# Three changes of order in a six-layer kernel: a state-space stage whose preparation of the next chunk stands one state earlier, expert results added while later experts still run, and attention B begun with half of the tokens

## The diff under test

- In the state-space stage every piece of the preparation stands one state earlier (transposes, projections, convolution, the splits, the exponential and the logarithm, GpSimd's `excess` and `less`), and so do the previous chunk's output projection and its addition to X. Left where they are: VectorE's `deltas` and GpSimd's `inputs` (state 14), the gate, and GpSimd's norms.
- In both expert stages the first half's results (four of eight pieces) are loaded and added in the steps of the second half's jobs, one add or one piece's statistics in a step. In V the first half of the output is stored there too.
- In U the moments of the first 16 tiles are made and attention B's buffers are cleared within the last jobs. `yb` is moved so that attention B's buffers don't overlap it. B begins after the last job; the other four pieces are loaded meanwhile, and added at the end of B's steps 0 to 7, and their moments follow in steps 8 to 10. B's first 13 steps are unrolled instead of 3.

```diff
 MASKED = -float(2 ** 100)
-NORMS = ("A", "F0", "F1", "U", "B", "C", "V")
+NORMS = ("A", "F0", "F1", "U", "B0", "B1", "C", "V")
 TOP = 30.0
...
             ysb = sb("ysb", [P, NYS, D], stack=w)
+            beside_pT = sb("beside_pT", [P, 2192], stack=w)
             yb = sb("yb", [P, 4, 2, YT, D], stack=w)
...
+        def half_variance(dve, ts):
+            variance(dve, lambda k: stats[:, ts, k], lambda k: nt[:, k, ts], mean[:, ts], s("var_ready"))
+
+        def half_root(act, ts, tag):
+            act.wait_ge(s("var_ready"), NORMS.index(tag) + 1)
+            nc.scalar.activation(nt[:, 1, ts], nt[:, 0, ts], ACT.Sqrt).then_inc(s("root_ready"), 1)
+
+        def half_correct(dve, ts, tag):
+            dve.wait_ge(s("root_ready"), NORMS.index(tag) + 1)
+            correct_root(dve, lambda k: nt[:, k, ts], rstd[:, ts])
+            dve.drain()
+
         def moments_vector(dve, tag):
...
         LAST = TILES - 1
-
+        BODY = YC + 5
+        FIRST, SECOND = slice(0, TB), slice(TB, TILES)
+        experts_u = {}
...
                     return
-                if a == "B":
-                    sync_first(sp)
                 with sp.Fori(0, (TILES - 2) // 2) as i:
...
             def vector(dve):
-                if a != "A":
+                if own:
                     clear(dve)
...
                     dve.drain()
+                    if a == "B" and isinstance(t, int) and t >= 0:
+                        c, k = divmod(t, 2)
+                        if c < YC // 2:
+                            experts_u["piece"](dve, YC // 2 + c, k)
+                        if t == YC:
+                            half_variance(dve, SECOND)
+                        if t == YC + 2:
+                            half_correct(dve, SECOND, "B1")
                     if a == "A" and isinstance(t, int) and t == LAST - 1:
...
-                if a != "A":
+                if own:
                     moments_vector(dve, a)
...
                     nc.vector.tensor_copy(kb[:, 0, :], keybias[:, 0:BPT])
-                steps(dve, step, LAST)
+                steps(dve, step, LAST, BODY if a == "B" else 3)
                 residual(LAST)
...
                         values_out(t + 2, p)
+                    if a == "B" and isinstance(t, int) and t == YC + 1:
+                        half_root(act, SECOND, "B1")
                     if a == "A" and isinstance(t, int) and t == LAST:
...
                 values_out(0)
-                steps(act, step, LAST)
+                if a == "B":
+                    experts_u["stores_landed"](act)
+                steps(act, step, LAST, BODY if a == "B" else 3)
...
-                table = {1: [(False, turn)],
-                         2: [(False, lambda c, q: project(c, q, (0, 1)))],
-                         3: [(False, lambda c, q: project(c, q, (2, 3)))],
-                         4: [(False, sres_free), (True, lambda c, q: project_out(c, q, (0, 1)))],
-                         5: [(True, lambda c, q: project_out(c, q, (2, 3))), conv((1, 0))],
-                         6: [conv((1, 1), (1, 2))], 7: [conv((1, 3), (0, 0))], 8: [conv((0, 1), (0, 2))],
-                         9: [conv((0, 3))], 10: [(False, project_x)], 11: [(False, project_dt)]}
+                table = {0: [(False, turn)],
+                         1: [(False, lambda c, q: project(c, q, (0, 1)))],
+                         2: [(False, lambda c, q: project(c, q, (2, 3)))],
+                         3: [(False, sres_free), (True, lambda c, q: project_out(c, q, (0, 1)))],
+                         4: [(True, lambda c, q: project_out(c, q, (2, 3))), conv((1, 0))],
+                         5: [conv((1, 1), (1, 2))], 6: [conv((1, 3), (0, 0))], 7: [conv((0, 1), (0, 2))],
+                         8: [conv((0, 3))], 9: [(False, project_x)], 10: [(False, project_dt)]}
...
-                front = ((1, evacuate), (2, x_in), (3, res), (9, x_conv), (10, d_raw), (11, split), (12, exponential),
-                         (13, logarithm))
+                front = ((0, evacuate), (1, x_in), (2, res), (8, x_conv), (9, d_raw), (10, split), (11, exponential),
+                         (12, logarithm))
                 table = {}
...
-                front = ((11, clip), (14, deltas))
+                front = ((10, clip), (14, deltas))
                 table = {}
...
                 table[LAG - 1] = [(True, gate)]
-                table[5] = [(True, finish)]
+                table[4] = [(True, finish)]
...
-                front = ((10, split1), (11, split2), (13, excess), (13, less), (14, inputs))
+                front = ((9, split1), (10, split2), (12, excess), (13, less), (14, inputs))
                 table = {}
...
+
+        def put_out(sp, c):
+            sp.wait_ge(s("ex_yb_used"), YC + c + 1)
+            sp.dma_start(out[c * YT * P:(c + 1) * YT * P, :].rearrange("(t p) d -> p t d", p=P),
+                         X[:, c * YT:(c + 1) * YT, :]).then_inc(s("out_done"), 16)
...
                     base[f"yb_in{q}"] = 16 * 2 * YC // 4
+            GATHER = NTB + NIN
+            NORM_AT = GATHER + 2 + (K + 1) * YC // 2
             B_T, B_UP, B_DN, B_LG, B_RK = (0, 1), (2, 3, 4, 5), (6, 7), (2, 3), (4, 5)
+
+            def stores_landed(eng, tiles):
+                for p in range(NYS):
+                    eng.wait_ge(Z[f"st{p}"], base[f"st{p}"] + 16 * tiles // NYS)
+
+            def add_up(dve, c, k):
+
+                x = X[:, c * YT:(c + 1) * YT, :]
+                if k == 0:
+                    dve.wait_ge(Z[f"yb_in{c % 4}"], base[f"yb_in{c % 4}"] + 16 * K * (c // 4 + 1))
+                last = nc.vector.tensor_tensor(x, x, yb[:, c % 4, k, :, :], ALU.add)
+                if k == K - 1:
+                    last.then_inc(Z["yb_used"], 1)
+
+            def statistics(c):
+                if K == 2:
+                    for t in range(c * YT, (c + 1) * YT):
+                        take_stats(X, t)
+
+            def piece(dve, c, k):
+                add_up(dve, c, k)
+                dve.drain()
+                if k == K - 1:
+                    statistics(c)
...
                         zero_rows(1, j - NTB // 2)
-                rows_there(1)
-                for j in range(NTB, NT):
-                    load(j, j % NIN)
-
-                for p in range(NYS):
-                    sp.wait_ge(Z[f"st{p}"], base[f"st{p}"] + 16 * NT // NYS)
-                for c in range(YC):
+                def gather(c):
                     if c >= 4:
...
                                      ).then_inc(Z[f"yb_in{c % 4}"], 16)
+
+                rows_there(1)
+                for j in range(NTB, NT):
+                    load(j, j % NIN)
+                    if j == GATHER:
+                        stores_landed(sp, NTB)
+                    if GATHER <= j < GATHER + YC // 2:
+                        gather(j - GATHER)
+                    if m == "V" and NT - YC // 2 <= j:
+                        put_out(sp, j - NT + YC // 2)
+
+                if m == "U":
+                    phases[4]["sync_first"](sp)
+                stores_landed(sp, NT)
+                for c in range(YC // 2, YC):
+                    gather(c)
...
                         activate(j, q)
+                    if m == "U" and j == NORM_AT + 2:
+                        half_root(act, FIRST, "B0")
...
                         bias_down(j - 2, (q - 2) % NIN)
+                    c, part = divmod(j - GATHER - 2, K + 1)
+                    if 0 <= c < YC // 2:
+                        dve.drain()
+                        if part < K:
+                            add_up(dve, c, part)
+                        else:
+                            statistics(c)
+                    if m == "U" and j == NORM_AT:
+                        half_variance(dve, FIRST)
+                    if m == "U" and j == NORM_AT + 4:
+                        half_correct(dve, FIRST, "B0")
+                    if m == "U" and j == NORM_AT + 6:
+                        phases[4]["clear"](dve)
...
-                for c in range(YC):
-                    x = X[:, c * YT:(c + 1) * YT, :]
-                    dve.wait_ge(Z[f"yb_in{c % 4}"], base[f"yb_in{c % 4}"] + 16 * K * (c // 4 + 1))
-                    last = nc.vector.tensor_tensor(x, x, yb[:, c % 4, 0, :, :], ALU.add)
-                    if K == 2:
-                        dve.drain()
-                        last = nc.vector.tensor_tensor(x, x, yb[:, c % 4, 1, :, :], ALU.add)
-                    last.then_inc(Z["yb_used"], 1)
-                    if K == 2:
-                        dve.drain()
-                        for t in range(c * YT, (c + 1) * YT):
-                            take_stats(X, t)
+                if m == "V":
+                    for c in range(YC // 2, YC):
+                        piece(dve, c, 0)
                 dve.drain()
...
         feed["ahead"].update(states)
-        phases = [attention("A"), feed, states, experts("U"), attention("B"), attention("C"), experts("V")]
+        experts_u.update(experts("U"))
```

(13 more changed lines are left out.)

## The computation

```python
x = x + _L0_xattn_ref(_layernorm(x), ctx_1024, ...)   # attention A, 16 heads, and a feed-forward
x = x + _L0_attn_ref(_layernorm(x), ...)              # state-space layer (16 states)
x = x + _L0_ffn_ref(_layernorm(x), ...)               # experts U: 8 experts, the best 2 for each token
x = x + _L1_xattn_ref(_layernorm(x), ctx_1024, ...)   # attention B
x = x + _L1_attn_ref(_layernorm(x), ...)              # attention C, within the sequence
x = x + _L1_ffn_ref(_layernorm(x), ...)               # experts V: 8 experts, the best 1
```

## The kernel as it stood

| | |
|---|---|
| time, median of 3 | 1965.59 us |
| profiled execution: time / span | 1963.5 us / 1961.7 us |
| granted TensorE clock, mean of the span | 0.918 |
| TensorE (PE) busy | 1626.6 us, 83% |
| VectorE (DVE) busy | 1290.5 us, 66% |
| ScalarE (ACT) busy | 977.0 us, 50% |
| GpSimd (POOL) busy | 811.4 us, 41% |
| state-space stage, one chunk | 68.3 us (from 701.16 to 769.44 us, the same GpSimd instruction in two chunks) |

### Profiler output for the unedited kernel

How to read it: one execution, slowest core, us unless ns; L and a number is a source line. 1 busy time by engine, 2 the same in 40 slices (tenths; PEclk the granted TensorE clock), 3 DMA queues, 4 the chain that set the end, 5 groups by cost and what they waited for, 6 DMA issues and landing times.

```text
span 1961.7 us, 55959 instructions
## 1 busy us (share of the span) xinstructions
PE 1626.6 (83%) x20443; PEld 1085.4 (55%) x20475; DVE 1290.5 (66%) x2784; ACT 977.0 (50%) x2260; POOL 811.4 (41%) x557
## 2 busy tenths in 40 slices
PE   4999997668778877987755899299999789998595
PEld 3777775433333333432245889266766556666585
DVE  5666665849889988989873444555555556666533
ACT  2555556567677676766323566133433333332363
POOL 0111113636787787777646755011111023221563
PEclk9999998889889989989957999699999989997798
DMA  5000030000000000000012322300000300000224
GB/s 140 15 16 16 13 108 1 1 1 1 1 1 1 1 0 1 0 0 1 0 39 66 92 59 57 99 16 16 13 13 20 95 2 0 0 0 7 69 73 117
DMA packets 91586, 57.26 MB, mean 29 GB/s; under 512 B 15880, under 2 KB 85379, under 8 KB 91456
## 3 DMA queue, kind: packets, MB, share of 16 engines
q1 hardware_dynamic: 80128, 40.87, 8.0%
q0 software_dynamic: 7168, 12.71, 2.0%
q10 hardware_dynamic: 4160, 2.10, 0.4%
HBM read 38.71 MB, written 19.01 MB: 29 GB/s over the span
## 4 chain that ended last, share of the span: by engine, by line
PE 63%; issue 9%; DVE 8%; POOL 6%; POOLq 5%; ACT 3%; DMA 3%; DVEq 2%; ACTq 0%; SPq 0%
PE PS L494 7%; PE PS L1215 6%; PE PS L1666 5%; PE PS L1655 5%; PE PS L531 4%; PE PS L499 4%; PE PS L538 3%; PE PS L521 3%; PE PS L1161 2%; PE PS L452 2%; PE PS L548 2%; POOL hC L1480 2%; PE PS L395 2%; PE PS L472 2%; POOL rows_by_expert L1926 2%
## 5 line engine op out<-in xcount | busy, mean ns | idle before, releaser
L843 POOL TENSOR_TENSOR qexp<-qT,mask 128x512 f32<-128x512 f32 (+1 forms) x96 | 127.3, 1326 | 717.2 <-DVE qT L640 457.2
L1480 POOL TENSOR_TENSOR hC<-hs,Cb 128x1024 f32<-128x1024 f32 x128 | 301.8, 2358 | 131.9 <-DVE hs L1402 80.0
L1402 DVE TENSOR_TENSOR_SCAN hs<-dA,PS 128x512 f32<-128x512 f32 x256 | 297.4, 1203 | 1.8 <-POOL hC L1480 1.8
L1215 PE MATMUL PS<-hC,ident 128*128 128x512 f32 x512 | 265.1, 643 | 10.8 <-POOL hC L1480 7.9
L652 DVE TENSOR_REDUCE negm<-PS 128x8 bf16<-128x1024 f32 (+1 forms) x160 | 194.9, 1218 | 55.2 <-PE PS L452 51.2
L803 ACT ACTIVATE pT<-PS 128x512 f32<-128x512 f32 x192 | 107.4, 595 | 163.0 <-PE PS L499 102.9
L1313 ACT ACTIVATE dA<-delta,Aneg 128x504 f32<-128x504 f32 x256 | 167.9, 705 | 28.0 <-DVE delta L1360 27.6
L1395 DVE TENSOR_TENSOR PS<-u,PS 128x512 f32<-128x512 f32 x256 | 163.5, 684 | 13.2 <-PE PS L1227 6.7
L1215 PEld LDWEIGHTS PS<-hC,ident 128*128 128x128 f32 x512 | 102.6, 206 | 121.5 <-issue 100.5
L1666 PE MATMUL PS<-E_W,hT 128*128 x1024 | 139.9, 280 | 11.8 <-issue 9.5
L494 PE MATMUL PS<-qexp,kT 32*128 32x256 f32 x1024 | 145.0, 400 | 3.8 <-ACT pT L800 1.6
(11 more groups left out here) (281 smaller groups left out, 3338.4 us busy)
## 6 DMA issues: line engine op xcount, KB each, us to landing
xin<-rows_by_expert SPq DMA_DIRECT2D x128, 65.0 KB
ctxb<-in_ctx SPq DMA_DIRECT2D x64, 128.0 KB, 2.1
E_W<-in_ffn_W SPq DMA_DIRECT2D x32, 256.0 KB, 5.4
yb<-rows_by_token_U SPq DMA_DIRECT2D x16, 256.0 KB, 4.7
rows_by_expert<-zrows SPq DMA_DIRECT2D x32, 65.0 KB
X<-in_x ACTq DMA_DIRECT2D x4, 512.0 KB, 6.7
yb<-rows_by_token_V SPq DMA_DIRECT2D x8, 256.0 KB, 3.9
out<-X SPq DMA_DIRECT2D x8, 256.0 KB, 4.0
```

Source lines behind the costliest of these rows:

```text
L843: nc.gpsimd.tensor_tensor(qexp[:, p, 0:QN].rearrange("p (b h q) -> p b h q", b=BPT, h=HG), qT[:, p, :].rearrange("p (b q) -> p b q", b=BPT ...
L1215: last = nc.tensor.matmul(PS[:, B_Y[m], :], ident[:], hC[:, n % NX, m, :], start=n == 0, stop=n == DSTATE - 1)
L1402: nc.vector.tensor_tensor_scan(hs[:, n % NH, m, :], dA[:, n % NA, m, :, :].rearrange("p b q -> p (b q)"), PS[:, B_X + m, :], 0.0, ALU.mult ...
L1480: nc.gpsimd.tensor_tensor(hC[:, n % NX, :, :], hs[:, n % NH, :, :], Cb[:, n % 2, :].unsqueeze(1).to_broadcast([P, HALVES, CHUNK]), ALU.mul ...
```

## On the chip

The edit cost 1.6% of the run time.

The changed kernel takes 2000.95 us (median of four runs, 1993.34 to 2002.21) and the kernel before 1966.86 us in the runs compared with it: the ratio is 1.0161, 95% interval 1.0131 to 1.0192. It is slower by 34 us. The profiled execution took 2000.5 us, its span is 1998.6 us.

What follows compares the result with a forecast made beforehand. TensorE's wait was taken to end last in two of three touched stretches. 1965.6 - 31 + 6 - 4.3 + 24 = 1960 us, set at 1958 as the clock may fall less than assumed; range 1936 to 1978.

Steps and rivals of the forecast that it cites:

- The shift costs 24 us: State-space stage: with the preparation one state earlier, some 3.5 us are lost at each of 7 chunk boundaries, 24 us.
- TensorE waits for the norms in state 0, 3.5 us at each of 7 boundaries: State-space stage: transposes waiting for GpSimd's norms now precede state 14's sum and state 1's broadcast; norms' end to state 2: 10.5 us for 5.9.
- VectorE's wait for sp_w goes: State-space stage: VectorE's 3.9 us wait goes, but GpSimd works without a gap, so the stretch to the norms' end shortens about 1 us.
- 31 us ahead of attention B go: Before attention B: with the first half ready, the first transpose needs only the last expert job's end; about 31 us of 33.6 go.
- 6 us of the moved work stay exposed: Expert jobs and B's first steps: 16 adds, 32 statistics and two moments land on VectorE, mostly hidden; 6 us exposed.
- 4.3 us at the end: Kernel's tail: four of the eight last adds and four stores leave it, saving 4.3 us.

## Afterwards

### Why the prediction was wrong

It said 1958 us, range 1936 to 1978, faster; the kernel took 2000.95 us, 34 us more than before.

**The main cause of the measured time** is ScalarE's piece `res` (the silu of the residual half), moved from behind state 3 of the state-space stage to behind state 2. It may not run before GpSimd's gated product of the chunk before has read the buffer that it writes, and that product hangs on VectorE's gate, which the change left behind state 1. ScalarE stood still for 3.8 us in each of six chunks in the trace (23.0 us in all, 0.1 us before), then had its two table loads of 1.28 us ahead of it, and the others starved behind it. The kernel before with nothing but the shift took 2026.3 us, and 2027.0 us with the output projection put back behind states 4 and 5; with `res` put back behind state 3 as well it took 1990.1 us and ScalarE's wait was 0.1 us. That is 36.9 us (34.8 us when each is set against the kernel before that ran beside it), more than the whole net loss. That moving `res` costs this is shown; that the wait does it, and not the place of the two table loads, rests on the traces, as no run moved the gate along.

**"The shift costs 24 us": the step that failed.** The shift alone cost 58.5 us (2026.3 for 1967.7 us). The prediction followed only the transposes, the first piece that the shift puts ahead of its input, and put every later piece at nothing. The chain through `res`, 35 to 37 us, makes up the missing 34.5 us.

**"TensorE waits for the norms in state 0, 3.5 us at each of 7 boundaries": right in mechanism and size.** Putting the transposes, the input projections and their evacuations back after `res` gave 19.7 us (1990.1 to 1970.4; 21.8 us against the kernels before beside them). The wait stands at six boundaries and not at seven, as there is no further chunk to prepare at the last: 3.3 to 3.6 us each. From the end of the norms to state 2 the changed kernel took 9.0 to 10.6 us at them, 10.1 us in the mean; 10.5 us were predicted, and 5.9 us stood before. The sum behind the wait took the predicted 3.6 us at five of the six and 2.8 us at one.

**"VectorE's wait for sp_w goes": wrong by a misreading.** GpSimd's `less`, which makes sp_w, was not moved, and the wait stayed at 3.1 us (3.9 us before). The step behind it, that the stretch up to the end of the norms shortens by only about 1 us, held: it took 20.2 us before, 19.6 to 20.1 us with the shift, and 19.1 us with `less` moved too. In time `less` wasn't without weight: the shift with `less` moved too took 2011.6 us in its one run, for 2026.3 us (2021.7 to 2032.1) without. Of the 10.1 us between the two traces that stretch is 4.4 us; the cause of the rest is open.

**"31 us ahead of attention B go": right.** The idle time of TensorE there went from 33.6 to 1.8 us, and B's first transposes begin 0.2 us ahead of the last store of U, where before they began 31.5 us behind it.

**"6 us of the moved work stay exposed": mis-sized.** In the kernel with the two expert changes and without the shift, the jobs of U took 11.8 us longer than before, the stretch from B's first transposes to the first store of V 4.7 us and the jobs of V 1.1 us: some 17.5 us. These are differences of single traces: in five kernels whose expert stages are those of before, the same stretches took 164.5 to 169.9, 588.2 to 591.6 and 93.7 to 95.7 us. A job of U takes 1.98 us and VectorE is idle for some 0.9 us of it, in two gaps of 0.4 to 0.5 us; an add of 0.69 us fits in neither, and each job that got one took 2.4 us. The page *PSUM — Partial Sum Buffer* of the Trainium skill (section "Engine vs sequencer instructions") says that the queues of ScalarE, VectorE and GpSimd are strict FIFO (first in, first out). By that rule an add put behind a job's result holds up the next result, and the trace agrees: 2.4 us from one result to the next for 1.98 us. It agrees at `res` too, where ScalarE did nothing of the decays behind it for 3.8 us.

**"4.3 us at the end": low.** The tail behind V's last store went from 19.5 to 12.1 us. Four adds less are 4.7 us of it, from 8.6 to 3.9 us. The output stores behind the last add, which the prediction named and gave no price, take 2.9 us for 5.7 us.

In sum, the parts outside the state-space stage were worth -23.9 us (1943.8 for 1967.7 us; -29.3 us was predicted) and the shift +58.5 us (+24 was predicted).

### What to carry to other kernels

A piece moved earlier in an in-order program is free only if its input is ready there. So each moved piece is to be asked what it waits for and whether the piece that ends that wait moved too: here the gate, the gated product and the norms stayed, and the two pieces that hang on them (`res` and the transposes) made their engines wait, and the others behind them. The first such piece found isn't the last; the list has to be gone through to its end. And a wait that vanishes when an instruction is moved away from it may come back one link down the same chain: undo the head of the chain, not the place where the most idle time is shown: putting the output projection back took TensorE's wait of 3.2 us away and gave it one of 4.1 us elsewhere, at the same time of the kernel.

Slack is to be counted in gaps and not in percent: VectorE was half idle in the jobs of U, and yet an add of 0.69 us made a job 0.4 us longer.

### What the runs showed of the hardware

TensorE's clock makes a wait cost more than its length. The sum of one state, four matmuls, takes 1.88 us at a granted clock of 1.00. Behind waits of 1.7 to 6.8 us it mostly took 2.5 to 3.6 us, up to 1.9 times as long, and the others wait for it. The slowest sums, 3.62 us, stand where the granted clock is near the lower of its two levels, 1.2 GHz. One of them begins at 736.52 us in the first of these windows, behind a wait of 6.42 us, and one of 1.88 us begins at 679.65 us in the second, behind a wait of 3.21 us (the kernel with the shift and `less` moved; the granted clock is the third number from the end):

```profile
736.00:741.00 5.00, 5.00 (x11) 2.35 (x10) 0.40 (x1) 1.80 (x4) 0.78 (x1) 0.52 0.00 0
676.00:683.00 7.00, 5.20 (x25) 3.42 (x26) 3.79 (x6) 6.96 (x11) 2.90 (x2) 1.00 0.00 0
```

The page *TensorE: Matmul & The Clock Gate* of the Trainium skill says (part 1, "What's actually happening") that the clock is 1.2 GHz behind idle time and 2.4 GHz when the engine is busy. The sums of 3.62 and 1.88 us agree with these two levels. What I had not expected is that the same program gets either: behind the same wait of 3.2 us for sres, one chunk had a granted clock of 1.00 and the next of 0.57, and in the whole they took 73.2 and 77.0 us in turn. A comparison of chunks within 4 us needs several of them.

Each table load of ScalarE's around sres took 1.28 us, and the next instruction began within 0.02 us of its end. In the changed kernel two of them stand in `res` and behind it, 2.6 us, which come on top of the wait of 3.84 us.
